# Storing a graph kernel's source indices in the order in which its index loads read them

**Profile.** How to read it: one execution, slowest core, us unless ns; L and a number is a source line. 1 busy time by engine, 2 the same in 40 slices (tenths; PEclk the granted TensorE clock), 3 DMA queues, 4 the chain that set the end, 5 groups by cost and what they waited for, 6 DMA issues and landing times. The chain is left out here.

```text
span 13757.7 us, 295184 instructions
## 1 busy us (share of the span) xinstructions
PE 8326.7 (61%) x62613; PEld 7265.9 (53%) x62614; DVE 7435.2 (54%) x24818; ACT 5979.8 (43%) x17066; POOL 9458.9 (69%) x10337
## 2 busy tenths in 40 slices
PE   5555555555655556565555665556565555557999
PEld 4444444455555455554445554445554455554699
DVE  5666776444555444554444554444454444446888
ACT  2344444344444344444344444344445222225887
POOL 2777775777775777775777775777774777773266
PEclk6666666555566555656555656555656778889999
DMA  7322232323332332332322333333322444446654
GB/s 92 55 55 54 55 55 44 55 55 55 55 55 50 55 55 55 55 55 51 55 55 55 54 55 59 55 55 55 55 54 54 108 111 112 115 117 198 221 147 136
DMA packets 1978473, 1026.20 MB, mean 75 GB/s; under 512 B 1607645, under 2 KB 1661116, under 8 KB 1977535
## 3 DMA queue, kind: packets, MB, share of 16 engines
q0 software_dynamic: 300288, 630.00, 20.4%
q1 hardware_dynamic: 1589416, 256.23, 12.5%
q10 hardware_dynamic: 87848, 131.57, 2.8%
HBM read 875.68 MB, written 142.21 MB: 74 GB/s over the span
## 5 line engine op out<-in xcount | busy, mean ns | idle before, releaser
L1024 POOL DMA_INDIRECT rows<-node_table,idx x9384 | 8898.7, 948 | 3510.4 <-issue 2858.0
L1461 PE MATMUL bank<-rows,hx 128*128 x14080 | 3280.2, 405 | 1679.7 <-DVE acc L1279 1654.9
L1461 PEld LDWEIGHTS bank<-rows,hx 128*128 128x128 f32 x14080 | 2852.6, 300 | 1934.6 <-issue 1909.8
L1528 ACT ACTIVATE hx<-work,hx 128x128 f32<-128x128 bf16 x7040 | 2228.4, 387 | 129.9 <-PE bank L1461 98.5
L1534 ACT ACTIVATE hx<-hx 128x1 f32<-128x1 f32 x1760 | 355.4, 202 | 4023.1 <-DVE hx L1261 4012.8
L1163 DVE TENSOR_TENSOR hx<-rows,late 128x8 f32 x1760 | 299.8, 170 | 2795.4 <-SPq L981 2404.1
L1145 DVE SCALAR_TENSOR_TENSOR work<-bank,group_base,dst_of 128x512 bf16<-128x512 f32 x2052 | 1528.5, 745 | 507.2 <-issue 506.9
L1386 PE MATMUL bank<-half_ident,work 128*128 128x128 bf16 x8800 | 1193.2, 283 | 900.4 <-DVE work L1145 466.9
L1386 PEld LDWEIGHTS bank<-half_ident,work 128*128 128x128 bf16 x8800 | 722.1, 121 | 1084.9 <-DVE work L1145 484.1
L1518 ACT ACTIVATE hx<-bank 128x512 bf16<-128x512 bf16 x1760 | 1016.5, 578 | 220.1 <-PE bank L1386 196.5
L2058 PE MATMUL bank<-ident,work 128*128 128x128 f32 x1760 | 578.5, 329 | 842.3 <-issue 457.2
(11 more groups left out here) (393 smaller groups left out, 13725.0 us busy)
## 6 DMA issues: line engine op xcount, KB each, us to landing
rows<-edge_features SPq DMA_DIRECT2D x831, 256.0 KB, 2.8
rows<-node_table,idx POOLq DMA_INDIRECT x9384
edge_features<-work ACTq DMA_DIRECT2D x440, 256.0 KB
work<-in_edge_attr SPq DMA_DIRECT2D x48, 256.0 KB, 7.2
node_table<-acc ACTq DMA_DIRECT2D x147, 65.0 KB
idx<-sources_by_quad SPq DMA_DIRECT2D x150, 32.0 KB
node_table<-hx SPq DMA_DIRECT2D x7, 458.5 KB, 4.1
node_table<-hx SPq DMA_DIRECT2D x1, 3209.5 KB
```

The source lines that it names most:

```text
L1024: nc.gpsimd.indirect_dma_start(rows[:, s, q * TW:(q + 1) * TW], None, tables[layer % 2], bass.IndirectOffsetOnAxis(ap=idx[:, half, s, q:q ...
L1461: ins = nc.tensor.matmul(bank[4 + r][:, 0:P + 1], room.weighted[:, r, q * P:(q + 1) * P], rows[:, at(slot), q * TW:q * TW + P + 1].rearran ...
L1528: ins = nc.scalar.activation(room.weighted[:, k % 2, q * P:(q + 1) * P], mask[:, k, q * P:(q + 1) * P], ACT.Identity, scale=room.weight[:, ...
```

**Starting point.**

| what | before |
|---|---|
| median of the runs | 13755.72 us |
| profiled execution's own time | 13759.42 us |
| its span | 13757.7 us |
| GpSimd busy | 9458.9 us (69%) |
| TensorE busy | 8326.7 us (61%) |
| DMA packets | 1978473, of which under 512 B 1607645 |
| queue q1 (SyncE's) | 1589416 packets, 256.23 MB, 12.5% of 16 engines |
| queue q0 (the gathers) | 300288 packets, 630.00 MB, 20.4% of 16 engines |
| gathers (L1024) | 9384, 948 ns each |
| index loads (L974 and L955) | 138 and 12, of 32 KB |
| store of the sources (L685) | one transfer of 781.2 KB, landed after 5.1 us |
| SyncE's wait for the other engines at the end of the block at L602 | 8.6 us |
| the same at the end of the block at L786 | 0.2 us |

**Computes.**

```python
def _gat_layer(x, src, dst, ea, W, We, a_src, a_dst, a_edge, b, n):
    h = x @ W
    s = (h @ a_src)[src] + (h @ a_dst)[dst] + (ea @ We) @ a_edge
    s = leaky_relu(s, 0.2)
    ex = exp(s - segment_max(s, dst)[dst])
    alpha = ex / segment_sum(ex, dst)[dst]
    return segment_sum(h[src] * alpha[:, None], dst) + b     # five of these
...
e = (h[dst] - h[src]) @ theta_w.T + h[src] @ phi_w.T          # and one of these
```

**Patch.** The DRAM tensor holds the indices in the order turn, partition, quad, tile. A turn's load is then 64 contiguous indices (256 bytes) per partition. The store becomes 24 transfers of 8,192 indices, each of which reads its indices 512 bytes apart and writes them one after another, an initial fill of the last turn, a wait of SyncE for all of these, and two transfers for the last 3,392 indices.

```diff
-    idx_turns = src_dram.rearrange("(t s q p) -> t p s q", s=RING, p=P, q=G)
+    idx_turns = src_dram.rearrange("(t p s q) -> t p s q", s=RING, p=P, q=G)
...
-        no_node = rows_flat[0:RING, 6100:6100 + (NTURN * RING * GE - E) // RING].bitcast(I32)
+        no_node = rows_flat[:, 7100:7100 + RING * G].bitcast(I32)
...
         def store_sources(sp, ids, strided):
-            sp.dma_start(src_dram[E:NTURN * RING * GE].rearrange("(p e) -> p e", p=RING), no_node)\
-                .then_inc(sources_stored, 16)
-            sp.dma_start(src_dram[0:E].rearrange("(p e) -> p e", p=EP), ids.rearrange("(p e) -> p e", p=EP),
-                         allow_slow_non_contiguous=strided)\
-                .then_inc(sources_stored, 16)
+            turn_of = RING * GE
+            full = (NTURN - 1) * turn_of
+            full_tiles, left = (E - full) // P, (E - full) % P
+            by_lane = src_dram[full:full + turn_of].rearrange("(p m) -> p m", p=P)
+            sp.dma_start(by_lane, no_node).then_inc(sources_stored, 16)
+            for t in range(NTURN - 1):
+                sp.dma_start(src_dram[t * turn_of:(t + 1) * turn_of].rearrange("(p m) -> p m", p=P),
+                             ids[t * turn_of:(t + 1) * turn_of].rearrange("(m p) -> p m", p=P),
+                             allow_slow_non_contiguous=True).then_inc(sources_stored, 16)
+            sp.wait_ge(sources_stored, 16 * NTURN)
+            if full_tiles:
+                sp.dma_start(by_lane[:, 0:full_tiles],
+                             ids[full:full + full_tiles * P].rearrange("(m p) -> p m", p=P),
+                             allow_slow_non_contiguous=True).then_inc(sources_stored, 16)
+            if left:
+                sp.dma_start(by_lane[0:left, full_tiles:full_tiles + 1],
+                             ids[full + full_tiles * P:E].rearrange("(p a) -> p a", a=1),
+                             allow_slow_non_contiguous=True).then_inc(sources_stored, 16)
...
-                sp.dma_start(idx[:, half, :, :], idx_turns[half], allow_slow_non_contiguous=True).then_inc(idx_landed[half], 16)
+                sp.dma_start(idx[:, half, :, :], idx_turns[half]).then_inc(idx_landed[half], 16)
...
-                        sp.dma_start(idx[:, half, :, :], idx_turns[at(turn * 2 + half)].rearrange("t p s q -> (t p) s q"),
-                                     allow_slow_non_contiguous=True)\
+                        sp.dma_start(idx[:, half, :, :], idx_turns[at(turn * 2 + half)].rearrange("t p s q -> (t p) s q"))\
                             .then_inc(idx_landed[half], 16)
...
-                sp.wait_ge(sources_stored, 32)
+                sp.wait_ge(sources_stored, 16 * (NTURN + (E % (RING * GE) >= P) + (E % P > 0)))
```

More of the change, by code:

```diff
@@ L342, in gnn_kernel @@
         mx2 = hx[:, :, :].rearrange("p b c -> p (b c)")[:, 0:2 * P].rearrange("p (r c) -> p r c", c=P)
-        no_node = rows_flat[0:RING, 6100:6100 + (NTURN * RING * GE - E) // RING].bitcast(I32)
-        assert 6600 >= PREV_AT + 2 * NGP and PREV_AT >= 2 * FLAGS_AT and (NTURN * RING * GE - E) % RING == 0
+        no_node = rows_flat[:, 7100:7100 + RING * G].bitcast(I32)
+        assert 6600 >= PREV_AT + 2 * NGP and PREV_AT >= 2 * FLAGS_AT and NTURN == E // (RING * GE) + 1 and RING * (G * TW) >= 7100 + RING * G
         node_ring = rows_flat[:, 0:12 * P].rearrange("p (i k c) -> p i k c", i=6, k=2)
```

**After the run.** New time over old: 1.1004, so slower.

The kernel after took 15135.55 us (median of 8 runs, 15119.47 to 15147.22) against 13753.60 us before in the same measurement (8 runs, 13751.13 to 13760.67): a ratio of 1.1004 with a 95% interval of 1.0992 to 1.1016, that is 1382 us more. The profiled executions have spans of 15162.3 us and 13757.7 us, 1404.6 us apart; the profiled execution after took 15164.0 us, 28 us above the median, so what follows from the traces adds up to 1404.6 us and not to 1382. The forecast was 13892 us.

What follows compares the result with a forecast made beforehand. The prediction took GpSimd's issuing of gathers to bound the passes, with the store added in the open: 13756 + 136 - 8 gives 13884 us, leaned up to 13892 us for the DRAM writes, range 13845 to 14010 us.

Steps and rivals of the forecast that it cites:

- What bounds the passes: In all six passes, GpSimd issuing gathers sets the end: one per 1.25 us, 9,384 times, with index loads beside this chain.
- The relief of 8 us: Contiguous index loads: 138 loads give back about 0.03 us each, 4 us in all; SyncE's queue in the opening perhaps another 4.
- The stay in the block: Before the first normalisation, SyncE waits for all 24 transfers in a block whose end all engines meet; 132 us stand open.
- The rival it named: SyncE's stay in the block is hidden, only the relief remains: 13748 us; chances 0.02 for faster, 0.03 for within 0.2%.
- The price of one storing transfer: Store before the first normalisation: 5 to 6 us per DRAM-to-DRAM transfer, estimated from index loads; 24 times 5.5 is 132 us.
- the upper end of the range: Store with four-byte writes into DRAM, absent from the trace: at 10 us per transfer 240 us, setting the limit of 14010 us.

**Why the direction was right and the size wrong.**

**The main cause.** The change takes 1382 us more because its 24 storing transfers write four-byte words side by side into DRAM, at 57.9 us per transfer of 8,192 words, 1389.5 us in all, while every other engine waits for the end of the block. With the same reads, but the words landed in SBUF first and then stored in runs of 256 bytes, the kernel took 13904 us, 136 us more than before. With the plain store of before and the same 24 transfers writing their words 64 bytes apart into a scratch tensor it took 14135 us, 377 us more than before.

The price of one transfer of 8,192 four-byte words, as the median time that it held SyncE's queue; the versions of rows 2 to 5 were run once each:

| read from | written to | distance from one word written to the next | median us |
|---|---|---|---|
| DRAM, strided | SBUF | 4 bytes | 4.8 |
| DRAM, strided | DRAM | 512 bytes | 14.2 |
| DRAM, strided | DRAM | 64 bytes | 15.1 |
| DRAM, in order | DRAM | 256 bytes | 18.2 |
| SBUF | DRAM | 4 bytes | 38.2 |
| DRAM, strided | DRAM | 4 bytes | 57.6 |

By these rows, of the 57.6 us about 5 are what the words cost into SBUF, 10 more come with DRAM as the target, and 42 more with their being neighbours there. The version that read in order and wrote 256 bytes apart filled the same 32 KB per transfer as the last one, so it isn't the small stretch of DRAM as such that costs.

**What bounds the passes: right, as far as the traces show.** The prediction said that GpSimd's gathers set the pace, one every 1.25 us, and that the index loads stand beside them. 9,384 gathers at 1.25 us are 11,730 of the 12404.6 us from the first gather to the last before. After the change the first gather starts 1395.0 us later and the last 1404.1 us later: the index loads were changed and the pace stayed. A faster or slower gather was not tried.

**The relief of 8 us: seen in the opening, not in the passes.** The prediction gave 4 us to each. With the contiguous loads alone, and the edges thereby paired with other sources, the first gather starts at 124.86 us instead of 128.85, the 4 us of the opening. But in seven traces with contiguous loads the time from the first gather to the last is 12404.0 to 12421.5 us, against 12404.6 us in the one trace before: no sign of the other 4 us. The DMA share in the five microseconds behind a load was 0.24 instead of 1.45, 1.2 million packets were gone, and the kernel with the contiguous loads alone took 13766.6 us against 13768.4 us, a ratio of 0.9998 (0.9989 to 1.0008). A gain of 8 us can't be excluded by that interval, and it can't be shown.

**The stay in the block: right.** The prediction said that the store stands in the open, since all engines meet at the block's end. VectorE stood idle for 1407.7 us there, where it had been 8.5 us before. The rival it named, the stay being hidden or the store running fast, didn't occur.

**The price of one storing transfer: the step that failed.** The prediction took 5 to 6 us each, 132 us in all, from an index load, the one strided transfer with four-byte words in the trace. But that load writes into SBUF. For that case the price was close: with the words read into SBUF, the 24 transfers took 118.7 us, 4.9 us each. That this whole version cost 136 us, to the microsecond what the prediction had added up, is partly luck: the reads were 13 us cheaper than forecast, and 13 us of stores from SBUF, which the forecast didn't have, took their place. For the transfer as the change has it, the term was 57.9 us instead of 5.5, ten times as much. The prediction saw that a four-byte write into DRAM had no row, but it bounded it at 10 us from nothing that it could name, and that guess became the upper end of the range, 14010 us. A range that left the unpriced kind of transfer open would have had to be far wider on that side.

The Trainium skill, DMA: Bandwidth & Descriptors, section Specifications, states that below 512 bytes the engines do a read-modify-write. By that rule all the four-byte writes here are such cases, apart or side by side. The runs show that the size of the write alone doesn't set the price: with four bytes each time a transfer took 4.8 us into SBUF, 14.2 and 15.1 us into DRAM with the words 512 and 64 bytes apart, and 57.6 us side by side. That each word is merged with its neighbours and waits for the write before it would fit these times; the runs show only the times, and why neighbours are slow stays open.

Into SBUF, 8,192 words over 16 engines in 4.8 us are 9.4 ns per word and engine; into DRAM side by side, 57.6 us times 16 over 8,192 is 112 ns. The single packets in the traces show where it comes from. While the words were read into SBUF none of the four-byte packets took more than 9 ns. In the change's store at least half still took no more than that, but 26% took over 100 ns, the longest 8.1 us, and these held 95% of the packets' time.

**What to carry to other kernels.**

A transfer is priced by its target too: take the price of small words from a row that has the same source, the same destination and the same distance between the words written, and where no row has, leave that side of the range open rather than name a round figure. When an array has to be transposed word by word in DRAM, let the words land in SBUF and store whole runs from there; here 24 units of 8,192 words took 131.5 us that way, from 53.25 to 184.75 us, instead of 1389.5 us. And a count of packets is no time: taking away 1.2 million that stood beside the chain of gathers gained 4 us in the opening and nothing that could be measured in the kernel's time, while bringing 0.2 million into the open cost a tenth of the run.

**What the runs showed of the hardware.**

- Words of four bytes written side by side into DRAM go at a twelfth of the rate of words written into SBUF (57.6 against 4.8 us per 8,192), and at about a quarter of that of words written 64 bytes apart (15.1 us). At least half of the packets took 9 ns or less in either case; in the slow one 26% took over 100 ns.
- The DMA share doesn't tell this apart from useful work: it was 1.23 during the slow store and 1.68 when the words came from SBUF, at 1 GB/s both times, so it counts time in which a packet is held up. With the reads in order and the writes 256 bytes apart it was 0.31 at 18.2 us per transfer: 0.31 times 16, about 5 packets, were under way at a time. What held that version back is open.
- Adjacent writes fed from SBUF took 38.2 us and fed by strided DRAM reads 57.6 us, although the reads by themselves take 4.8 us. Why the two together take more than their sum is open.
